# Graph network kernel: in the three edge passes by source, 32 of 392 gathered tiles come from TensorE as products of one-hots with the table in SBUF

## The chip, the cores and the metric

The kernel runs on one core of one Trainium2 chip. The metric is the device time of one execution in microseconds, the median of three runs; lower is better. The engines are named as in the profile: PE is TensorE (PEld its weight loads), DVE is VectorE, ACT is ScalarE, POOL is GpSimd, SP is SyncE.

## What is computed

Four graph blocks run one after the other on 3125 nodes with 256 features and 50000 edges (sorted by destination), each followed by a residual sum and a layer norm. The change is in the last block, which has three layers of this form:

```python
def _L3_gnn_ref(x, src, dst, thetas, phis, gammas, betas):
    for l in range(thetas.shape[0]):
        xi = x[src]
        xj = x[dst]
        e = jax.nn.relu((xj - xi) @ thetas[l].T + xi @ phis[l].T)
        agg = jax.ops.segment_max(e, src, num_segments=N)
        agg = jnp.where(agg < -1e+30, 0.0, agg)
        mu = agg.mean(axis=0)
        var = agg.var(axis=0)
        x = jax.nn.relu((agg - mu) * jax.lax.rsqrt(var + BN_EPS) * gammas[l] + betas[l])
    return x
```

## The kernel before, in words

The relu and the term of xi are the same for all edges of one source node, so they move out of the maximum. What is left by edge is a row of the node table x @ theta (3125 rows of 256 fp32, 1 KB each, in HBM as `T`), chosen by the edge's destination. `BYSRC` holds these row numbers with the edges ordered by source. The maximum over the edges of one source is a chain: each of the 128 partitions walks 392 edges one after the other, and `mask` (LOWE) is 0 where the edge has the same source as the one before it and a large negative number where a new source begins.

**An edge pass** (`edge_pass`, passes e0 to e7; e5, e6 and e7 are the ones by source) walks 392 tiles of 128 edges in 98 groups of GT = 4 tiles:

- POOL issues one indirect DMA for each tile (L1287): 128 rows of the table go to one tile slot of `G` in WORK, which has slots for SETS = 6 groups. Ahead of group g (from 6 on) it waits until the chain is through group g - 6.
- DVE runs the chain: one `scalar_tensor_tensor` of 128x256 fp32 for each tile (`link`, L1336), out = max(out of the tile before + mask, gathered tile), ahead of a group's first link a wait for that group's gathers and for a free output slot (OB = 4 groups).
- SP stores each finished group of four output tiles to HBM (`edge_results`, L1270, 512 KB).
- In e6 and e7 the own term of the node (x @ (phi - theta)) is computed beside it: in each of the first 25 groups PE makes one tile of 128 nodes with two matmuls (L1543) and ACT moves it into `C` (L1551). In e5 `C` is there already.

The node table is also in SBUF during these passes: it is written into `AGG` (25 tiles of 128 nodes) and stored from there to HBM, before e5 by the products n6, before e6 and e7 by the batch norm.

**A batch norm** (`batch_norm`, bn0 to bn2) follows each of the three passes. POOL gathers the 25 tiles of chain ends (L1370), DVE mends chains that cross partitions (L1006), PE turns each tile and adds the own term on the way (L1393, L1394), ACT writes the turned tile, with the relu, into `YT` (L1421), which lies in `YBASE`. DVE takes the statistics (L1452), ACT scales (L1429), PE multiplies by the next theta (L1410), DVE copies into `AGG` (L1483), SP stores the table. The passes and stages are separated by barriers.

The order of the work on each engine is the order in which the code is written; `pipelined(total, unroll, eng, *steps)` calls each step's function for group s + lead in step s, step by step. A wait stops everything behind it on its engine.

## Time and profile before

| | us |
|---|---|
| median of 3 runs (lowest, highest) | 4953.31 (4953.1, 4954.34) |
| the profiled execution, its own time | 4953.84 |
| its span in the trace | 4952.1 |
| PE, DVE, ACT, POOL busy in the span | 1536.7, 3038.0, 1030.4, 3312.7 |

The span begins with the first instruction and ends with the last; the difference to the time lies around it. The busy time of a matmul is modelled, as matmuls are pipelined. An fp32 matmul shows as two records of PE, so 100 records are 50 matmuls of the code. The clock PEclk is a share of 2.4 GHz: 0.5 is the lower of TensorE's two levels (1.2 GHz), 1.0 the upper, and numbers between are a mean over time.

### The profile page before, as it was taken

How to read it: one execution, taken by the hardware profiler on the slowest of the kernel's cores; microseconds unless marked ns; L12 is line 12 of the kernel's file. 1: busy time of each engine (PE TensorE's matmuls, PEld its weight loads, DVE VectorE, ACT ScalarE, POOL GpSimd, SP SyncE). 2: the span in 40 equal slices, each digit the busy share in tenths (PEclk: the TensorE clock that was granted, in tenths of full speed). 3: DMA queues.
4: the chain of work that ended last, by engine and by line, in shares of the span. 5: the costliest groups of instructions: out<-in, count | busy, mean ns of one | idle time of the engine just before them, and what ended most of it. 6: DMA issues, size and time to landing. Idle time of an engine off the chain costs nothing. (4 is left out here: it accounts for less than half of the span.)

```text
span 4952.1 us, 34938 instructions
## 1 busy us (share of the span) xinstructions
PE 1536.7 (31%) x7148; PEld 1042.4 (21%) x7148; DVE 3038.0 (61%) x9035; ACT 1030.4 (21%) x2614; POOL 3312.7 (67%) x3435
## 2 busy tenths in 40 slices
PE   6221075556655565444620001400006000330004
PEld 5110053334433343111310001300005000230003
DVE  5897565566565668999868888633334333433335
ACT  3333334443444432000121111200002000110002
POOL 3777747776577755777657774177775777657774
PEclk8555575556655577666665555755558555665556
DMA  2766636665466634666446664166654666456663
GB/s 87 231 194 222 209 121 208 208 208 179 153 206 210 207 105 135 205 204 205 149 136 221 218 222 135 59 206 205 206 188 139 204 204 208 150 177 204 206 203 120
DMA packets 319655, 898.09 MB, mean 181 GB/s; under 512 B 75371, under 2 KB 111576, under 8 KB 319320
## 3 DMA queue, kind: packets, MB, share of 16 engines
q0 software_dynamic: 161760, 439.40, 31.9%
q1 hardware_dynamic: 157688, 456.53, 24.6%
q14 instruction: 151, 1.24, 0.1%
q8 instruction: 56, 0.92, 0.1%
HBM read 449.86 MB, written 445.80 MB: 181 GB/s over the span
## 5 line engine op out<-in xcount | busy, mean ns | idle before, releaser
L1287 POOL DMA_INDIRECT WORK<-table,SRCI x1568 | 1510.7, 963 | 641.7 <-issue 512.7
L1287 POOL DMA_INDIRECT WORK<-table,BYSRC x1176 | 1145.9, 974 | 562.3 <-issue 437.8
L1336 DVE SCALAR_TENSOR_TENSOR WORK<-WORK,LOWE 128x256 f32<-128x256 f32 x1564 | 762.8, 488 | 965.2 <-DMA WORK<-table,BYSRC 893.1
L1336 DVE SCALAR_TENSOR_TENSOR WORK<-WORK,NST,e_mv 128x256 f32<-128x256 f32 x1173 | 562.9, 480 | 499.6 <-ACT e_mv L1306 256.6
L1306 ACT ACTIVATE e_mv<-WORK,WE 128x256 f32<-128x256 f32 x1176 | 491.3, 463 | 831.2 <-DMA WORK<-table,SRCI 793.0
L990 PE MATMUL bn_ps<-ident,WORK 128*128 128x128 f32 x6 | 2.0, 434 | 1489.9 <-PEq L148 1489.9
L1641 POOL DMA_INDIRECT WORK<-table_attention,SRCI x392 | 373.4, 953 | 119.4 <-issue 118.8
L990 PEld LDWEIGHTS bn_ps<-ident,WORK 128*128 128x128 f32 x6 | 0.9, 203 | 1491.0 <-issue 1491.0
L1418 ACT ACTIVATE WORK<-bn_ps 128x256 f32<-128x256 f32 x3 | 1.1, 383 | 1495.2 <-PE bn_ps L1001 1495.2
L961 PE MATMUL e_hi<-ARENA 128*128 128x392 bf16 x392 | 188.4, 481 | 254.7 <-DVE ARENA L947 254.7
L897 PE MATMUL e_rb<-ARENA 98*128 98x128 bf16 x392 | 114.8, 293 | 443.7 <-ACT ARENA L913 443.7
L899 PE MATMUL e_ra<-ARENA 98*128 98x32 f32 x784 | 249.0, 411 | 0.0
L899 PEld LDWEIGHTS e_ra<-ARENA 98*128 98x128 f32 x784 | 196.2, 310 | 45.8
L897 PEld LDWEIGHTS e_rb<-ARENA 98*128 98x128 bf16 x392 | 95.8, 244 | 461.5 <-ACT ARENA L913 461.5
L961 PE MATMUL e_lo<-ARENA 128*128 128x392 bf16 x392 | 192.7, 492 | 0.0
L1766 DVE SCALAR_TENSOR_TENSOR WORK<-WORK,NST,att_g 128x256 f32<-128x256 f32 x343 | 164.9, 481 | 21.2 <-DVE att_g L1749 10.4
L1801 PE MATMUL comb<-ident,WORK 128*8 128x128 f32 x1 | 0.4, 372 | 527.7 <-PEq L148 527.7
L1144 PE MATMUL n_x<-WORK 128*128 128x256 f32 x200 | 72.2, 452 | 206.7 <-DVE WORK L1061 198.3
L887 PE MATMUL e_rt<-identb,ARENA 128*98 128x128 bf16 x392 | 132.5, 338 | 12.3 <-DVE ARENA L263 12.3
L946 DVE TENSOR_SCALAR ARENA<-iota_b,ARENA 128x128 bf16<-128x128 bf16 x392 | 128.9, 329 | 0.0
L945 DVE TENSOR_SCALAR ARENA<-iota_h,ARENA 128x392 bf16<-128x392 f16 x392 | 128.4, 327 | 0.2 <-DVEq L938 0.2
L961 PEld LDWEIGHTS e_hi<-ARENA 128*128 128x128 bf16 x392 | 49.4, 126 | 364.9 <-DVE ARENA L947 323.3
(355 smaller groups left out, 4379.1 us busy)
## 6 DMA issues: line engine op xcount, KB each, us to landing
edge_results<-WORK SPq DMA_DIRECT2D x686, 512.0 KB, 3.2
edge_results_attention<-WORK SPq DMA_DIRECT2D x98, 544.0 KB, 3.2
WORK<-table,SRCI POOLq DMA_INDIRECT x1568, 3.0
table<-ARENA SPq DMA_DIRECT2D x35, 640.0 KB, 3.2
WORK<-table,BYSRC POOLq DMA_INDIRECT x1176, 3.0
WORK<-table_attention,SRCI POOLq DMA_INDIRECT x392, 3.1
table_attention<-ARENA SPq DMA_DIRECT2D x5, 660.0 KB
X<-in_x SPq DMA_DIRECT2D x4, 640.0 KB
```

Of the source, the lines that this page charges most:

```text
L887: eng.transpose(turned_hot[0:HI, 0, n * P:(n + 1) * P], rank_hi[:, b, n, :], identb[:, :])
L897: eng.matmul(pb[:, cols], rank_t[0:HI, b, 0, cols], rank_t[0:HI, b, 0, cols], start=True, stop=False)
L899: last = eng.matmul(pa[:, n * LO:(n + 1) * LO], rank_tf[0:HI, b, cols], HIST[0:HI, ds((k + first) * RB + n, 1), :].rearrange("p o l -> p ( ...
L945: eng.tensor_scalar(oh_place[:, b, n, :], iota_h[:, :], place_hi[:, ds(t, 1)], None, ALU.is_equal)
L946: eng.tensor_scalar(oh_pay[:, b, n, 0, :], iota_b[:, :], place_lo[:, ds(t, 1)], pay_hi[:, ds(t, 1)], ALU.is_equal, ALU.mult)
L961: last = eng.matmul(sums[d][:, :], oh_pay[:, q % 2, n, d, :], oh_place[:, q % 2, n, :], start=False, stop=False)
L1144: eng.matmul(xps[:, t % 2, 0:D], SEL[:, slot, :], CARRY if crossing else ENDS, start=True, stop=True).then_inc(crossed, 1)
L1287: eng.indirect_dma_start(G[:, q * GT + k, 0:D], None, T, bass.IndirectOffsetOnAxis(ap=index[:, t:t + 1], axis=0)).then_inc(got[q].sem, 16)
L1306: last = eng.activation(bank[:, k * D:(k + 1) * D], G[:, first + k, 0:D], ACT.Copy, scale=WE[:, ds(g * GT + (2 * h + k), 1)])
L1336: eng.scalar_tensor_tensor(O[:, q % OB, k, :], behind, mask[:, ds(g * GT + k, 1)], here, op0, op1).then_inc(linked, 1)
L1641: eng.indirect_dma_start(G[:, q * GT + k, :], None, T2, bass.IndirectOffsetOnAxis(ap=SRCI[:, t:t + 1], axis=0)).then_inc(got[q].sem, 16)
L1766: eng.scalar_tensor_tensor(OA[:, i, t, 0:D], OA[:, i, t - 1, 0:D] if t else scaled_row, NST[:, ds(b * BT + t, 1)], here, ALU.mult, ALU.add ...
```

## The change

In e5, e6 and e7 the last tile of 32 of the 98 groups (`PICKS`: groups 0, 4, 7, 10, ... 92, 95, mostly every third) is no longer gathered. PE computes it: with the table in `AGG`, the tile is the sum over the 25 node tiles of (one-hot of nodes by edges) times (128 nodes x 256 features), 25 fp32 matmuls that accumulate in one PSUM bank. For this

- DVE writes a diagonal matrix of the 128 edges' row numbers (`lay_out`, 7 groups ahead), PE multiplies it by ones, so that each partition has all 128 row numbers (`spread_nodes`), and DVE compares them with each partition's own node numbers in five instructions of 128x640 (`one_hots`, 5 groups ahead), five node tiles each;
- PE then runs `pick`: first the spreading matmul of the *next* pick, then for each of the five pieces a wait for its one-hots and five matmuls. There are two buffers of one-hots and four PSUM banks of results. The own term of the group comes behind it on PE;
- the chain's fourth link of such a group waits for the result and reads it from PSUM;
- POOL issues 360 gathers in a pass, not 392, and the counts that the chain waits for follow (`dmas`).

The one-hots lie in `YBASE` (`hot_rows`), so the turned tiles of the batch norm move from `YT` to `CT`, a view of the own term's buffer `C`: ACT writes the turned tile over the own term that it was added to, and the later reads go by `CT[:, t, k, :]`. The own term of e6 and e7 overwrites its own input there. In the unweighted passes the PSUM tensor `mv` is no longer reserved.

```diff
-        def edge_pass(name, index, ops, mask, weighted, beside=nothing_beside):
+        def edge_pass(name, index, ops, mask, weighted, beside=nothing_beside, picks=()):
             op0, op1 = ops
             U = 2 * SETS
+            pick_of = {g: i for i, g in enumerate(picks)}
+            CH, BITS = 5, NT // 5
+            hot_rows, diag, node_of, key = carve(YBASE, ((2, NT, P), F32), ((2, P), F32), ((NG,), F32), ((NT,), F32))
+
+            def dmas(g):
+
+                return sum(GT - (k in pick_of) for k in range(g % SETS, g + 1, SETS))
...
-                        for k in range(GT):
+                        for k in range(GT - (g in pick_of)):
...
+                    def spread_nodes(i):
+
+                        if i < len(picks):
+                            eng.wait_ge(laid, i + 1)
+                            if i >= 2:
+                                eng.wait_ge(hots, (i - 1) * BITS)
+                            eng.matmul(rows_ps[:, i % 2, 0:P], ones[:, :], diag[:, i % 2, :], start=True, stop=True).then_inc(spread, 1)
+
+                    def pick(g, q, turn):
+                        if g not in pick_of:
+                            return
+                        i = pick_of[g]
+                        if i == 0:
+                            spread_nodes(0)
+                        spread_nodes(i + 1)
+                        if i >= 4:
+                            eng.wait_ge(linked, (picks[i - 4] + 1) * GT + 8)
+                        for c in range(BITS):
+                            eng.wait_ge(hots, i * BITS + c + 1)
+                            for j in range(c * CH, (c + 1) * CH):
+                                n = P if j < NT - 1 else LAST
+                                last = eng.matmul(made_ps[:, i % 4, 0:D], hot_rows[0:n, i % 2, j, :], AGG[0:n, j, :], start=j == 0, stop=j == NT - 1)
+                            last.then_inc(used, 1)
...
+                                if k == GT - 1 and g in pick_of:
+                                    eng.wait_ge(used, (pick_of[g] + 1) * BITS)
+                                    here = made_ps[:, pick_of[g] % 4, 0:D]
...
+                    def lay_out(g, q, turn):
+                        if g in pick_of:
+                            i = pick_of[g]
+                            if i >= 2:
+                                eng.wait_ge(spread, i - 1)
+                            eng.tensor_scalar(diag[:, i % 2, :], ident[:, :], node_of[:, g:g + 1], None, ALU.mult).then_inc(laid, 1)
+
+                    def one_hots(g, q, turn):
+                        if g in pick_of:
+                            i = pick_of[g]
+                            eng.wait_ge(spread, i + 1)
+                            for c in range(BITS):
+                                if i >= 2:
+                                    eng.wait_ge(used, (i - 2) * BITS + c + 1)
+                                at = slice(c * CH, (c + 1) * CH)
+                                eng.tensor_tensor(hot_rows[:, i % 2, at, :], rows_ps[:, i % 2, 0:P].unsqueeze(1).broadcast_to([P, CH, P]),
+                                                  key[:, at].unsqueeze(2).broadcast_to([P, CH, P]), ALU.is_equal).then_inc(hots, 1)
...
+                    picking = [(lay_out, 7), (one_hots, 5)] if picks else []
...
-        YT = YBASE[:, 0:2 * NP].rearrange("p (k n) -> p k n", k=2)
+        CT = C[:, :, 0:D].rearrange("p t (k n) -> p t k n", k=2)
...
-                        eng.activation(YT[:, :, t * P:(t + 1) * P], tps[:, t % 2, 0:D].rearrange("p (k n) -> p k n", k=2),
-                                       ACT.Relu).then_inc(evicted, 1)
+                        eng.activation(C[:, t, 0:D], tps[:, t % 2, 0:D], ACT.Relu).then_inc(evicted, 1)
...
+        PICKS = [g for g in range(NG) if g * 32 // NG != (g - 1) * 32 // NG]
```

On PE, at the start of e6 (behind the barrier after bn0), there stood before the own terms alone, 50 matmuls in one row:

```order
L1290 UNCONDITIONAL_BRANCH
L1543 MATMUL e_own<-TURNED,ARENA 128x256 x50
L148 UNCONDITIONAL_BRANCH
```

Now the picks stand among them; `e_pr` is the spreading, `e_pm` the 25 matmuls of a pick:

```order
L1304 UNCONDITIONAL_BRANCH
L1312 MATMUL e_pr<-ARENA,ones 128x128 x2
L1327 MATMUL e_pm<-ARENA 128x256 x25
L1607 MATMUL e_own<-TURNED,ARENA 128x256 x8
L1312 MATMUL e_pr<-ARENA,ones 128x128
L1327 MATMUL e_pm<-ARENA 128x256 x25
L1607 MATMUL e_own<-TURNED,ARENA 128x256 x6
L1312 MATMUL e_pr<-ARENA,ones 128x128
L1327 MATMUL e_pm<-ARENA 128x256 x25
```

What moved: each own term now stands behind the pick of its group, six own matmuls (three groups) between two picks.

On DVE, at the start of e5, a copy and 391 links stood in one row before. Now, with the links of a picked tile as those that also read `e_pm`:

```order
L1385 TENSOR_SCALAR ARENA<-ident,ARENA 128x128
L1395 TENSOR_TENSOR ARENA<-e_pr,ARENA 128x640 x5
L1385 TENSOR_SCALAR ARENA<-ident,ARENA 128x128
L1395 TENSOR_TENSOR ARENA<-e_pr,ARENA 128x640 x5
L1385 TENSOR_SCALAR ARENA<-ident,ARENA 128x128
L1374 COPY WORK<-WORK 128x256
L1378 SCALAR_TENSOR_TENSOR WORK<-WORK,LOWE 128x256 x2
L1378 SCALAR_TENSOR_TENSOR WORK<-WORK,LOWE,e_pm 128x256
L1378 SCALAR_TENSOR_TENSOR WORK<-WORK,LOWE 128x256 x4
L1395 TENSOR_TENSOR ARENA<-e_pr,ARENA 128x640 x5
L1378 SCALAR_TENSOR_TENSOR WORK<-WORK,LOWE 128x256 x4
L1385 TENSOR_SCALAR ARENA<-ident,ARENA 128x128
```

What moved: two picks' one-hots stand ahead of the first link, and from then on five compares stand ahead of a group's links once in three groups.

On POOL, one pass by source before and now:

```order
-L1287 DMA WORK<-table,BYSRC 128x256 x392
-L148 UNCONDITIONAL_BRANCH
-L136 UNCONDITIONAL_BRANCH
-L142 ISA
-L1365 UNCONDITIONAL_BRANCH
-L1370 DMA ARENA<-edge_results,end_src 128x256 x25
+L1291 UNCONDITIONAL_BRANCH
+L1301 DMA WORK<-table,BYSRC 128x256 x360
```

What changed there is the number of gathers; nothing is put among them.

## Rows read from the trace of the kernel before

**Rows 1.** Page, parts 1 to 3: busy time, 40 slices, DMA queues.

```profile
PE 1536.7 (31%) x7148; PEld 1042.4 (21%) x7148; DVE 3038.0 (61%) x9035; ACT 1030.4 (21%) x2614; POOL 3312.7 (67%) x3435
...
q0 software_dynamic: 161760, 439.40, 31.9%
q1 hardware_dynamic: 157688, 456.53, 24.6%
```

**Rows 2.** Windows by stage (e5, bn0, e6, bn1, e7, bn2); columns in the first row.

```profile
core 0: us, PE busy (x) PEld busy (x) DVE busy (x) ACT busy (x) POOL busy (x), PEclk, DMA share, GB/s
3190.00:3700.00 510.00, 0.00 (x0) 0.00 (x0) 190.85 (x392) 0.00 (x0) 381.74 (x392) 0.50 0.63 202
3700.00:3776.00 76.00, 62.53 (x354) 55.15 (x354) 37.27 (x98) 18.39 (x37) 23.62 (x25) 0.87 0.29 94
3776.00:4283.00 507.00, 23.51 (x100) 20.10 (x100) 191.02 (x392) 9.58 (x25) 381.89 (x392) 0.52 0.63 202
4360.50:4867.00 506.50, 23.16 (x100) 19.75 (x98) 190.70 (x392) 9.58 (x25) 382.31 (x392) 0.52 0.63 202
```

**Rows 3.** Timeline of POOL in e5: first gather, its end, then bn0.

```profile
3194.36 0.94 POOL L1287 DMA_INDIRECT WORK<-table,BYSRC  x1 [121.11 <-PEq L148]
3195.61 0.95 POOL L1287 DMA_INDIRECT WORK<-table,BYSRC  x1 [0.30 <-issue]
...
3694.07 1.15 POOL L1287 DMA_INDIRECT WORK<-table,BYSRC  x1 [0.30 <-issue]
3704.74 0.94 POOL L1370 DMA_INDIRECT ARENA<-edge_results,end_src  x1 [9.53 <-POOLq L148]
```

**Rows 4.** Groups by line in e6 (3776 to 4280): busy, mean ns, idle before.

```profile
L1287 POOL DMA_INDIRECT WORK<-table,BYSRC x392 | 381.9, 974 | 160.9 <-issue 160.3 <-DVE WORK L1336 0.6
L1336 DVE SCALAR_TENSOR_TENSOR WORK<-WORK,LOWE 128x256 f32<-128x256 f32 x387 | 188.8, 488 | 305.0 <-DMA WORK<-table,BYSRC 294.6
```

**Rows 5.** Timeline of DVE in e5: its first links and its last.

```profile
3200.88 0.29 DVE L1332 COPY WORK<-WORK 128x256 f32<-128x256 f32 x1 [11.08 <-DMA WORK<-table,BYSRC]
3201.20 1.52 DVE L1336 SCALAR_TENSOR_TENSOR WORK<-WORK,LOWE 128x256 f32<-128x256 f32 x3
3207.04 2.06 DVE L1336 SCALAR_TENSOR_TENSOR WORK<-WORK,LOWE 128x256 f32<-128x256 f32 x4 [4.31 <-DMA WORK<-table,BYSRC]
...
3697.69 2.04 DVE L1336 SCALAR_TENSOR_TENSOR WORK<-WORK,LOWE 128x256 f32<-128x256 f32 x4 [2.77 <-DMA WORK<-table,BYSRC]
```

**Rows 6.** Timelines of PE: own terms of e6; bn0's first and a later pair.

```profile
3776.67 23.51 PE L1543 MATMUL e_own<-TURNED,ARENA 128*128 128x256 f32 x100 [4.15 <-PEq L148]
...
3706.70 2.07 PE L1384 MATMUL bn_ps<-WORK 128*128 128x256 f32 x4 [0.47 <-ACT WORK L1418]
...
3713.61 0.39 PE L1393 MATMUL bn_t<-ident,ARENA 128*128 128x128 f32 x2
3713.83 0.39 PE L1394 MATMUL bn_t<-ident,ARENA 128*128 128x128 f32 x2
```

**Rows 7.** Timeline of ACT in e6: the own terms, one per two matmuls.

```profile
3778.15 0.38 ACT L1551 ACTIVATE ARENA<-e_own 128x256 f32<-128x256 f32 x1 [23.68 <-PE e_own L1543]
3779.86 0.38 ACT L1551 ACTIVATE ARENA<-e_own 128x256 f32<-128x256 f32 x1 [1.32 <-PE e_own L1543]
3781.22 0.38 ACT L1551 ACTIVATE ARENA<-e_own 128x256 f32<-128x256 f32 x1 [0.98 <-PE e_own L1543]
3782.08 0.38 ACT L1551 ACTIVATE ARENA<-e_own 128x256 f32<-128x256 f32 x1 [0.48 <-PE e_own L1543]
...
3799.35 0.38 ACT L1551 ACTIVATE ARENA<-e_own 128x256 f32<-128x256 f32 x1 [0.48 <-PE e_own L1543]
```

**Rows 8.** Groups by line, shapes apart, whole span: DVE instructions nearest to the new ones.

```profile
L1749 DVE TENSOR_TENSOR att_g<-WORK,att_p 128x512 f32<-128x512 f32 x196 | 125.0, 682 | 0.0
L1735 DVE TENSOR_TENSOR ARENA<-WORK,att_p 128x256 f32<-128x256 f32 x48 | 19.8, 413 | 0.0
L1446 DVE TENSOR_SCALAR WORK<-iota_b,KJ 128x128 f32<-128x128 bf16 x75 | 21.8, 308 | 0.0
```

**Rows 9.** Groups by line and the window of e3, a pass with DVE nearly full.

```profile
L1287 POOL DMA_INDIRECT WORK<-table,SRCI x392 | 383.7, 979 | 159.9 <-issue 119.1 <-ACTq L148 40.8
L946 DVE TENSOR_SCALAR ARENA<-iota_b,ARENA 128x128 bf16<-128x128 bf16 x389 | 128.0, 329 | 0.0
...
1910.00:2411.00 501.00, 242.76 (x775) 91.47 (x776) 460.08 (x1564) 0.00 (x0) 382.19 (x391) 0.64 0.64 203
```

**Rows 10.** Timeline of ACT in bn0: one turned tile, then the scaling.

```profile
3712.93 0.38 ACT L1421 ACTIVATE ARENA<-bn_t 128x256 f32<-128x256 f32 x1 [1.87 <-PE bn_t L1394]
...
3746.25 8.22 ACT L1429 ACTIVATE ARENA<-ARENA,BF 128x640 f32<-128x640 f32 x10 [0.88 <-DVEq L1479]
```

More of the change, by code:

```diff
@@ L1256, in edge_pass @@
                 moved, linked = (st.sem(n) for n in ("moved", "linked"))
-                mv = st.stack.enter_context(nc.psum_tensor(f"{name}_mv", [P, 4, 2 * D], F32))
+                if weighted:
+                    mv = st.stack.enter_context(nc.psum_tensor(f"{name}_mv", [P, 4, 2 * D], F32))
+                if picks:
+                    keyed, laid, spread, hots, used = (st.sem(n) for n in ("keyed", "laid", "spread", "hots", "used"))
+                    rows_ps = st.stack.enter_context(nc.psum_tensor(f"{name}_pr", [P, 2, 512], F32))
+                    made_ps = st.stack.enter_context(nc.psum_tensor(f"{name}_pm", [P, 4, 512], F32))
                 side = beside(st, name)
@@ L1291, in _ @@
                 def _(eng):
+                    def spread_nodes(i):
[19 more added lines that the diff above has]
+                            last.then_inc(used, 1)
                     early, late = beside_on("tensor", eng)
-                    if early or late:
-                        pipelined(NG, U, eng, *early, *late, flat=flat)
+                    steps = [*early, *([(pick, 0)] if picks else []), *late]
+                    if steps:
+                        pipelined(NG, U, eng, *steps, flat=flat)
                     if "tensor_end" in side:
@@ L1336, in link @@
                             eng.scalar_tensor_tensor(O[:, q % OB, k, :], behind, mask[:, ds(g * GT + k, 1)], here, op0, op1).then_inc(linked, 1)
+                    def lay_out(g, q, turn):
[14 more added lines that the diff above has]
+                                                  key[:, at].unsqueeze(2).broadcast_to([P, CH, P]), ALU.is_equal).then_inc(hots, 1)
+                    if picks:
+                        eng.tensor_copy(node_of[:, :], index.rearrange("p (g k) -> p g k", k=GT)[:, :, GT - 1]).then_inc(keyed, 1)
+                        eng.tensor_scalar(key[:, :], iota_b[:, 0:NT], float(P), iota_p[:, 0:1], ALU.mult, ALU.add).then_inc(keyed, 1)
+                        eng.wait_ge(keyed, 2)
+                    picking = [(lay_out, 7), (one_hots, 5)] if picks else []
                     early, late = beside_on("vector", eng)
-                    pipelined(NG, U, eng, *early, (link, 0), *late, flat=flat, head=0 if flat else U)
+                    pipelined(NG, U, eng, *early, *picking, (link, 0), *late, flat=flat, head=0 if flat else U)
                     if "vector_end" in side:
@@ L1342, in edge_pass @@
             for q in range(SETS):
-                got[q].close(GT * ((NG - q + SETS - 1) // SETS))
-        YT = YBASE[:, 0:2 * NP].rearrange("p (k n) -> p k n", k=2)
+                got[q].close(dmas(NG - 1 - (NG - 1 - q) % SETS))
+        CT = C[:, :, 0:D].rearrange("p t (k n) -> p t k n", k=2)
         BNS, BMV, BF = sb("BNS", [P, 2, 7, 6]), sb("BMV", [P, 2, 2]), sb("BF", [P, 2, 2])
@@ L1402, in _ @@
                     for t in range(NT):
-                        nodes = slice(t * P, (t + 1) * P)
                         if t % u == 0:
@@ L1409, in _ @@
                             if w1 is not None:
-                                last = eng.matmul(ps[:, t % 4, 0:D], YT[:, k, nodes], w1[:, k, :], start=k == 0, stop=k == 1)
+                                last = eng.matmul(ps[:, t % 4, 0:D], CT[:, t, k, :], w1[:, k, :], start=k == 0, stop=k == 1)
                             else:
-                                last = eng.transpose(ps[:, t % 4, k * P:(k + 1) * P], YT[:, k, nodes], ident[:, :])
+                                last = eng.transpose(ps[:, t % 4, k * P:(k + 1) * P], CT[:, t, k, :], ident[:, :])
                         last.then_inc(made, 1)
@@ L1426, in _ @@
                     for c in range(NT // u):
-                        nodes = slice(c * u * P, (c + 1) * u * P)
                         for k in range(2):
-                            eng.activation(YT[:, k, nodes], YT[:, k, nodes], ACT.Relu, bias=BF[:, k, 1:2], scale=BF[:, k, 0:1]).then_inc(normed, 1)
+                            tiles = CT[:, c * u:(c + 1) * u, k, :]
+                            eng.activation(tiles, tiles, ACT.Relu, bias=BF[:, k, 1:2], scale=BF[:, k, 0:1]).then_inc(normed, 1)
                     if w1 is None:
@@ L1451, in sums @@
                         for k in range(2):
-                            c.inc(eng.bn_stats(BNS[:, k, j, :], YT[:, k, 4 * j * P:min((4 * j + 4) * P, N)]))
+                            c.inc(eng.bn_stats(BNS[:, k, j, :], CT[:, 4 * j:4 * j + 4, k, :] if j < 6 else CT[:, NT - 1, k, 0:LAST]))
                     eng.wait_ge(ends_turned, 1)
@@ L1529, in batch_norm, with own_term_beside @@
                 g.close(u)
-        def own_term_beside(layer):
+        def own_term_beside(w):
             def beside(st, name):
@@ L1542, in multiply @@
                             for k in range(2):
-                                last = eng.matmul(own[:, g % 2, 0:D], YT[:, k, g * P:(g + 1) * P], DF3[:, layer, k, :], start=k == 0, stop=k == 1)
+                                last = eng.matmul(own[:, g % 2, 0:D], CT[:, g, k, :], w[:, k, :], start=k == 0, stop=k == 1)
                             last.then_inc(made, 1)
@@ L1916, in flow_l3 @@
             for l in range(LAYERS):
-                edge_pass(f"e{5 + l}", BYSRC, (ALU.add, ALU.max), LOWE, False, own_term_beside(l) if l else nothing_beside)
+                edge_pass(f"e{5 + l}", BYSRC, (ALU.add, ALU.max), LOWE, False, own_term_beside(DF3[:, l]) if l else nothing_beside, picks=PICKS)
                 if l < LAYERS - 1:
```

2 lines of the change are left out of this document (1 added, 1 removed).

## The prediction, made before the changed kernel had run

> **What bounds the kernel now.** I read the busy shares first: over the whole span POOL leads with 67%, DVE has 61%, PE 31%, and the two DMA queues together take 57% of the 16 engines [rows 1]. No engine is full as a mean, so the stages must be read one by one. The windows show that e5, e6 and e7 are alike: about 506 us, in which DVE is busy 191 us, PE 0 to 24 us, and POOL 382 us with 392 gathers, while the DMA engines are at 0.63 [rows 2]. POOL's own timeline says what sets this length: it starts a gather at 3194.36, the next at 3195.61, with 0.30 us of pure issue time in between and no wait, and so on to the last one, which ends at 3695.22 [rows 3]. The 392 gathers take 500.86 us, 1.278 us each; the shortest period is 1.25 us. In e6 the wait of a gather for the chain sums to 0.6 us [rows 4]. DVE on the other side waits for gathers before nearly every group (295 us in e6 [rows 4]), and its last four links start 2.5 us after POOL's last gather and end at 3699.73 [rows 5]. So a pass is POOL's issue time plus a tail of 4.5 us of landing and last links, plus the store and the barrier up to 3704.74 [rows 3]. Whoever shortens POOL's queue by a gather shortens the pass by its period, until something else becomes later than POOL.
>
> **What the change removes.** 32 gathers in each of three passes, 96 in all. By the mean period that is 96 x 1.278 = 122.7 us, by the shortest period 96 x 1.25 = 120.0 us: some gathers show 1.15 us in place of 0.95, and whether fewer of these are met is open. I take 121 us, between the two. POOL is then done after 360 gathers, 460 us a pass, or 14.4 us for each of the 32 picks. Everything new must fit into 14.4 us per pick.
>
> **What it adds on PE.** One pick is 25 fp32 matmuls of 128x256. The own terms have the same size: behind the first three, ACT gets one term of two matmuls each 0.864 us (3782.08 to 3799.35 is 20 times that) [rows 7], so 0.432 us per matmul and 10.8 us for 25. That is at 2.4 GHz; bn0's first two, at 1.2 GHz, take 2.07 us, about twice as much [rows 6]. The spreading matmul of 128x128 is two records of 0.22 us start to start for the pair [rows 6]. A pick is then 11.0 us of 14.4, or 32 x 11.0 = 353 us of 460. In e6 and e7 the first 25 groups also have the own terms: 8 picks (88.3 us) and 25 x 0.864 = 21.6 us make 110 us, in which POOL issues 92 gathers, 117.6 us. Both fit, the second with 7.6 us to spare.
>
> **Does PE keep its clock?** Before, PE was idle for 500 us ahead of bn0 and stood at 1.2 GHz; the mean clock of e5 is 0.50, that of bn0, where PE works almost without a pause, 0.87 [rows 2]. The 25 own terms begin cold and need 23.51 us where 21.6 would do, so a cold start costs 1.9 us [rows 6]; in bn0, with pauses at its start, the upper level is there some 6 us after 3706.70, which by half the speed costs 2.9 us at most [rows 6]. If each pick had to start cold it would take 12.9 to 13.9 us, still below 14.4 and with next to no idle time left, in which the clock would hardly fall. So I expect PE at the upper level for most of the passes, and no bound by it outside the first 25 groups of e6 and e7.
>
> **What it adds on DVE.** A compare of 128x640 with one PSUM and one SBUF input does not occur before. Its nearest rows are multiplications of the same kind: 413 ns at 256 elements, 682 ns at 512 [rows 8]; the line through both gives 817 ns at 640, five are 4.1 us. A lower bound is the slope alone, 0.67 us; an upper one, if the broadcast of both inputs halved the rate, 1.5 us. The nearest in kind decides: 0.82. The diagonal is a tensor_scalar of 128x128, 0.31 us [rows 8]. Per pick DVE has 12.25 links at 0.51 us (four in 2.04 [rows 5]), 6.3 us, and 4.4 us of new work: 10.7 of 14.4. The link of a picked tile is no longer behind a gather but behind PE. These instructions stand in DVE's queue ahead of the links of a group, whose results POOL waits for only six groups later: a block of 4.1 us delays the links by up to that, and POOL is 28 us (22 gathers) ahead. So they cost nothing as long as that lead is there. Without it each pick would cost its 4.4 us less DVE's wait of about 2.8 us per group, which is again about nothing.
>
> **The start of a pass** is where the lead could go. The first link of a picked tile needs: two small copies and the diagonal, about 1 us; the spreading, about 1 us; the compares, 4.1 us, with PE starting behind the diagonal of the third pick; 25 matmuls from cold, 13.7 us. The result is there some 20 us after the start, when the first three tiles came at 6.5 us [rows 3, 5]. POOL needs group 0's slots only after 22 gathers, 27.5 us. Group 4's result follows 11 to 14.5 us later (four own terms are in between in e6 and e7), about 34 us, and POOL needs it after 37 gathers, at 47 us. It fits with 7 us at the first and 13 us at the second.
>
> **The rest.** In the batch norms ACT writes a turned tile in one piece, not two, and reads for the scaling with a step between tiles; a tile takes 0.38 us, ten scalings 8.22 us [rows 10], and I see no reason for either to change. bn_stats, the matmuls and the copies have the same sizes. PSUM that is reserved or not costs nothing. The tail of a pass has no pick: the last is in group 95, and groups 96 and 97 follow. I put all this at 0, within 1 us a stage.
>
> **DVE against POOL.** More DVE work could slow the gathers' issue. e3 is the row for this: there DVE is busy 460 of 501 us, with three tensor_scalars on SBUF for each tile, and a gather takes 979 ns, not the 974 of e6 [rows 4, 9]. 360 gathers x 5 ns are 1.8 us a pass, and DVE after the change is less busy than that. I take 0 to 2 us. The Trainium skill, page "SBUF — State Buffer", section "Who interferes with whom", says that a tensor_scalar in a mode that takes both ports locks GpSimd out for its whole length, which a tensor_tensor with one SBUF input does not. By that rule the 96 diagonals would each be able to hold POOL 0.31 us, 30 us in all, and the sum would be 4863; e3's 979 ns speak against it.
>
> **The sum.** The profiled execution took 4953.84 us (span 4952.1), 0.5 us above the median. 4953.84 - 121 = 4832.8; from the median 4832.
>
> **Rivals.**
>
> *PE late in places, 0.12.* Each pick starts cold (13.9 us). In e6 and e7 the first 25 groups then ask for 8 x 13.9 + 21.6 = 133 us of PE in 118 us. It is 15 us behind on top of its start, the chain follows, POOL's lead is used up, and 5 to 9 us a pass come through. For it: PE idles 3 us a pick once it is ahead. 4832 + 15 = 4847.
>
> *PE becomes the bound and the kernel slower, 0.06.* This is the case on the other side. It decides where a pick takes more than 501 / 32 = 15.6 us, a mean of 0.62 us per matmul, which is 43% of them at 1.2 GHz. e3 shows that a PE working in bursts has a mean clock of 0.64 [rows 9]. At that clock a matmul is 0.432 / 0.64 = 0.675 us, a pick 17.2 us, e5 takes 556 us and e6 and e7 up to 34 more for the own terms: 4953 + 55 + 2 x 88 = about 5185; all at 1.2 GHz it would be some 5650. Against it: a PE that is the bound never pauses, and without a pause it was at the upper level in bn0 and in the own terms.
>
> *Gathers slowed by DVE's diagonals, 0.05:* 4832 + 30 = 4862, worked out above.
>
> *DVE becomes the bound, 0.03.* At 1.5 us a compare it has 6.3 + 0.3 + 7.5 = 14.1 us a pick, just inside; with waits 14.7, 10 us a pass: 4862.
>
> *The change does not do what it says, 0.02:* the time between gathers is not POOL's own but is paced by what the DMA engines take. Then fewer gathers would bring only part. For it: the DMA share of 0.63; against it the constant 0.30 us between gathers and the same 1.25 us in bn0, at a share of 0.29 [rows 2, 3]. About 4950.
>
> *My forecast, 0.72:* 4832, by itself 4824 to 4841.
>
> **How the numbers follow.** Likeliest 4832. From 4822 (all three passes at the mean period, and up to 3 us a pass from fewer long gathers) to 4866 holds the forecast, the late PE and the two cases at 4862, together 0.92; the upper end is kept there because the costs at the start of a pass and of the compares are bounds and not rows. 0.2% is 10 us, about what a measurement of this kernel can tell from no change. Faster by more than that: 0.72 + 0.12 + 0.05 + 0.03 = 0.92. Slower: 0.06. Within: 0.02.
>
> **What would show it.** Right: 360 gathers in 458 to 462 us in each pass, still 0.30 us apart without waits; PE's 25 records of a pick in about 11 us and a clock above 0.85 in the passes; compares near 0.82 us; DVE waiting for gathers, not for `e_pm`; the batch norms as long as before. Wrong: a POOL that waits for the chain, links that wait for `e_pm` pick after pick, PE records twice as long in the middle of a pass, gathers with a mean above 1.0 us.

## The result, and the profile after

| | before | after |
|---|---|---|
| median (lowest to highest, executions) | 4955.8 us (4953.1 to 4959.36, 8) | 4823.17 us (4817.49 to 4827.44, 8) |
| ratio, 95% interval | | 0.973 (0.972 to 0.9741) |
| profiled execution, its span | 4953.84, 4952.1 | 4826.75, 4825.0 |

The change makes the kernel 2.7% faster. Applied to the 4953.31 us of the start, the ratio gives 4819.6 us (4814.6 to 4825.0). The forecast was 4832 with a range from 4822: the gain is 133 us where 121 were expected, and the time lies 2.4 us below the range. The interval of the ratio reaches across that edge, so the miss is small; what it consists of is worked out below.

The page of after: engines with busy time, share and instructions (answers to [rows 1]), and two of the costliest groups.

```profile
PE 2715.1 (56%) x12140; PEld 2008.1 (42%) x12140; DVE 3407.2 (71%) x9617; ACT 1030.4 (21%) x2614; POOL 3214.7 (67%) x3339
...
L1301 POOL DMA_INDIRECT WORK<-table,BYSRC x1080 | 1045.9, 968 | 536.8 <-issue 370.5
...
L1395 DVE TENSOR_TENSOR ARENA<-e_pr,ARENA 128x640 f32<-128x640 f32 x480 | 359.1, 813 | 43.2 <-PE e_pr L1312 43.2
```

Windows of after: e5, bn0, e6, e7 (answers to [rows 2]).

```profile
core 0: us, PE busy (x) PEld busy (x) DVE busy (x) ACT busy (x) POOL busy (x), PEclk, DMA share, GB/s
3200.00:3662.00 462.00, 387.69 (x1664) 321.17 (x1664) 312.90 (x584) 0.00 (x0) 348.38 (x360) 0.92 0.65 213
3662.00:3739.00 77.00, 62.63 (x354) 55.30 (x354) 38.02 (x102) 18.40 (x37) 23.70 (x25) 0.88 0.29 93
3739.00:4202.00 463.00, 401.95 (x1764) 335.11 (x1764) 312.98 (x584) 9.57 (x25) 348.97 (x360) 0.94 0.65 212
4278.40:4741.00 462.60, 402.80 (x1764) 335.72 (x1764) 313.53 (x584) 9.57 (x25) 348.55 (x360) 0.94 0.65 213
```

Timeline of POOL in e5 of after: the first two gathers, the last one, and bn0's first (answers to [rows 3]).

```profile
3200.17 0.94 POOL L1301 DMA_INDIRECT WORK<-table,BYSRC  x1 [125.73 <-ACTq L148]
3201.42 0.95 POOL L1301 DMA_INDIRECT WORK<-table,BYSRC  x1 [0.31 <-issue]
...
3656.82 1.09 POOL L1301 DMA_INDIRECT WORK<-table,BYSRC  x1 [0.30 <-issue]
3666.39 0.95 POOL L1435 DMA_INDIRECT ARENA<-edge_results,end_src  x1 [8.48 <-POOLq L148]
```

PE and DVE are much busier in the passes, POOL less. A pass, from the start of its first gather to the end of its last, takes 457.74 us (3200.17 to 3657.91) where it took 500.86, and the step from there to bn0's first gather is 8.48 us where it was 9.52. All three passes alike, the gap between the spans comes apart so:

| part of the span | before | after | difference |
|---|---|---|---|
| gathers of e5, e6, e7 | 500.86 + 500.98 + 501.42 | 457.74 + 458.33 + 457.93 | -129.3 |
| steps into bn0, bn1, bn2 | 9.52 + 9.52 + 9.61 | 8.48 + 8.80 + 8.41 | -3.0 |
| start of the program to e5's first gather | 3194.4 | 3200.2 | +5.8 |
| the rest | | | -0.7 |

The third line is in code that the change does not touch (below). The first two, with the rest, make 133.0 us, close to what the executions' ratio says (133.8). In the passes, 96 gathers at 1.25 us are 120.0 of the 129.3 us. The remaining 9.3 us come from the gathers that stayed: 1176 of them took 33.3 us more than 1.25 each, 1080 take 24.0 us more.

Groups by line in e6 of after (answers to [rows 4]); behind the mean, the idle time ahead of them and what ended it.

```profile
L1301 POOL DMA_INDIRECT WORK<-table,BYSRC x360 | 349.0, 969 | 151.1 <-issue 138.9 <-DVE WORK L1378 12.2
L1378 DVE SCALAR_TENSOR_TENSOR WORK<-WORK,LOWE 128x256 f32<-128x256 f32 x359 | 174.6, 486 | 104.9 <-DMA WORK<-table,BYSRC 90.4 <-issue 2.8
L1378 DVE SCALAR_TENSOR_TENSOR WORK<-WORK,LOWE,e_pm 128x256 f32<-128x256 f32 x32 | 15.4, 480 | 24.5 <-PE e_pm L1327 22.3
L1385 DVE TENSOR_SCALAR ARENA<-ident,ARENA 128x128 f32<-128x128 f32 x32 | 10.4, 325 | 0.0
```

Its waits in e6: the waiting engine and line, what it waited for, us in total, times, the longest.

```profile
DVE WORK L1378 <- DMA WORK<-table,BYSRC: 90.4, 44, 5.0
PE e_pr L1312 <- DVE ARENA L1385: 42.3, 17, 6.2
DVE WORK L1378 <- PE e_pm L1327: 22.3, 11, 8.0
DVE ARENA L1395 <- PE e_pr L1312: 20.7, 10, 2.5
POOL WORK L1301 <- DVE WORK L1378: 12.2, 40, 0.3
```

POOL's 12.2 us for the chain are 40 times 0.3, the same 0.30 us that every gather has in front of it: POOL never really waits. DVE still waits mostly for gathers. The mean gather of e6 fell from 974 to 969 ns although DVE now does two thirds more.

### The profile page after: what moved, and what is told of

Its sections match the earlier page's. It is cut to its first block and busy times, and to the rows that moved or that the text cites. A ratio compares the mean times of both kernels' runs of the same rounds, so it can differ in the third digit from the quotient of the medians.

```text
span 4825.0 us, 45770 instructions
## 1 busy us (share of the span) xinstructions
PE 2715.1 (56%) x12140; PEld 2008.1 (42%) x12140; DVE 3407.2 (71%) x9617; ACT 1030.4 (21%) x2614; POOL 3214.7 (67%) x3339
## 5 line engine op out<-in xcount | busy, mean ns | idle before, releaser
L1301 POOL DMA_INDIRECT WORK<-table,BYSRC x1080 | 1045.9, 968 | 536.8 <-issue 370.5
L1327 PE MATMUL e_pm<-ARENA 128*128 128x256 f32 (+1 forms) x4800 | 1115.0, 392 | 0.0
L1327 PEld LDWEIGHTS e_pm<-ARENA 128*128 128x128 f32 (+1 forms) x4800 | 929.6, 197 | 159.6 <-issue 32.2
L1378 DVE SCALAR_TENSOR_TENSOR WORK<-WORK,LOWE 128x256 f32<-128x256 f32 x1468 | 714.7, 487 | 385.0 <-DMA WORK<-table,BYSRC 300.1
L1395 DVE TENSOR_TENSOR ARENA<-e_pr,ARENA 128x640 f32<-128x640 f32 x480 | 359.1, 813 | 43.2 <-PE e_pr L1312 43.2
L961 PE MATMUL e_hi<-ARENA 128*128 128x392 bf16 x392 | 205.9, 525 | 228.3 <-DVE ARENA L947 228.3
L961 PE MATMUL e_lo<-ARENA 128*128 128x392 bf16 x392 | 208.4, 532 | 0.0
L778 PE MATMUL e_hd<-ARENA 128*98 128x32 bf16 x392 | 41.5, 245 | 214.6 <-DVE ARENA L730 214.6
```

Of the source, the lines that this page charges most:

```text
L778: last = eng.matmul(hd[0:HI, 0:LO], dhi[:, g % 2, k, :], dlo[:, g % 2, k, :], start=g == 0 and k == 0, stop=g == groups - 1 and k == DB - 1)
L961: last = eng.matmul(sums[d][:, :], oh_pay[:, q % 2, n, d, :], oh_place[:, q % 2, n, :], start=False, stop=False)
L1301: eng.indirect_dma_start(G[:, q * GT + k, 0:D], None, T, bass.IndirectOffsetOnAxis(ap=index[:, t:t + 1], axis=0)).then_inc(got[q].sem, 16)
L1327: last = eng.matmul(made_ps[:, i % 4, 0:D], hot_rows[0:n, i % 2, j, :], AGG[0:n, j, :], start=j == 0, stop=j == NT - 1)
L1378: eng.scalar_tensor_tensor(O[:, q % OB, k, :], behind, mask[:, ds(g * GT + k, 1)], here, op0, op1).then_inc(linked, 1)
L1395: eng.tensor_tensor(hot_rows[:, i % 2, at, :], rows_ps[:, i % 2, 0:P].unsqueeze(1).broadcast_to([P, CH, P]), key[:, at].unsqueeze(2).broad ...
```

## Which gathers are long

Most gathers show 0.94 or 0.95 us, some 1.1 to 1.2. Two stretches of e5 of after, POOL and then DVE (each row: start, duration, line, names; x4 is four instructions on end):

```profile
3246.22 0.95 POOL L1301 DMA_INDIRECT WORK<-table,BYSRC  x1 [0.30 <-issue]
3247.47 1.20 POOL L1301 DMA_INDIRECT WORK<-table,BYSRC  x1 [0.30 <-DVE WORK L1378]
...
3250.22 1.21 POOL L1301 DMA_INDIRECT WORK<-table,BYSRC  x1 [0.30 <-issue]
```

```profile
3242.88 3.00 DVE L1395 TENSOR_TENSOR ARENA<-e_pr,ARENA 128x640 f32<-128x640 f32 x4
3245.81 2.03 DVE L1378 SCALAR_TENSOR_TENSOR WORK<-WORK,LOWE 128x256 f32<-128x256 f32 x4
...
3249.08 2.05 DVE L1378 SCALAR_TENSOR_TENSOR WORK<-WORK,LOWE 128x256 f32<-128x256 f32 x4 [1.04 <-DMA WORK<-table,BYSRC]
```

The long gathers at 3247.47 and 3250.22 run beside links (DVE to 3247.84, and 3249.08 to 3251.13), the one at 3246.22 does too and is not long. The same laid over each other for whole passes, "long" being over 1.00 us, and an overlap of 0.05 us or less counted as none:

| e5 / e6 / e7 | gathers in a pass | long | long among those beside no link |
|---|---|---|---|
| before | 392 | 58 / 57 / 61 | 0 of 182 / 179 / 183 |
| after | 360 | 50 / 53 / 46 | 0 of 85 / 86 / 90 that met compares alone |

In these passes no gather is long unless a link runs beside it, and of those that meet one about a quarter are. A link reads three things, and both large ones, the tile and the chain's own result, lie in SBUF. The link of a picked tile reads the tile from PSUM: 30 gathers of after meet such a link and no other, and none of them is long. A compare reads one input from PSUM and one from SBUF. The Trainium skill, page "SBUF — State Buffer", section "Who interferes with whom", says that a DVE instruction with two SBUF inputs contends with a GpSimd instruction that reads SBUF, and one with at most one SBUF input, outside the modes with two ports, does not. The trace agrees: links lengthen a gather from 0.95 us to 1.2, compares do not. The diagonals, for which the prediction had set out the part of that section on two ports as a rival, ran by themselves beside 13 gathers of after, and none of the 13 is long.

Which of the gathers beside a link become long is a matter of the moment, and the traces show a good part of it. Where one link follows another without a pause and starts 0.25 to 0.40 us after a gather's own start, that gather is long: 136 of 136 in before (of its 176 long ones) and 99 of 99 in after (of 149). Where the link at that moment is the first after a pause of DVE, none of 7 in before and none of 56 in after is long. So whatever shifts the links against the gathers changes the number of long gathers.

## Experiments

The theory at this point: (A) the new work costs nothing, the removed gathers bring their 1.25 us each, and the rest of the gain is that fewer of the gathers that stay are long. The rivals: (B) the new layout (turned tiles in the own term's buffer) brings part of the gain; (C) PE's being at work shortens the gathers or the step into the batch norm; (D) the excess over 1.25 us is POOL's own and has nothing to do with links.

**e1_layout**: all of the change but no tile from PE.

```diff
-        PICKS = [g for g in range(NG) if g * 32 // NG != (g - 1) * 32 // NG]
+        PICKS = ()
```

> The changed kernel with no picks: all 392 tiles are gathered, only the turned tiles lie in the own term's buffer. Theory A (the gain is POOL's shorter queue): as the kernel before, 4953 within 5 us, batch norms as long as before. Theory B (the new place of the turned tiles brings a part): 5 to 12 us below the kernel before, in shorter batch norms.

Measured: 4955.43 us (10 executions), ratio to before 1.0005 (0.9995 to 1.0016). The passes take 500.57, 501.3 and 501.58 us, the steps 9.52 to 9.61. Rival B is out: the layout costs nothing and brings nothing.

**e2_gathers_only**: the kernel before with 32 gathers less in each pass, and nothing in their place. The fourth link of those groups takes the third tile a second time, so DVE does as many links as before and the picked edges are left out of the result.

```diff
-                        for k in range(GT):
+                        for k in range(GT - (g in less)):
...
-                                here = G[:, q % SETS * GT + k, 0:D]
+                                here = G[:, q % SETS * GT + k - (k == GT - 1 and g in less), 0:D]
```

> The kernel before with the same 32 gathers less per pass and nothing in their place: the fourth link of such a group takes the third tile again, so those edges' rows are left out. PE does nothing new. Theory A: a pass has 360 gathers in about 460 us and the 9.5 us from the last gather to the batch norm's first stay, since PE is idle as before; 4955 less 122, about 4833. If the shorter step into the batch norm comes from the smaller number of gathers and not from PE's being busy, it is 8.5 us here too. If the long gathers fall only because the links read PSUM, their share stays at that of before, 0.15.

Measured: 4815.07 us (4 executions), 0.9714 (0.9698 to 0.973), 18 us under what was expected. The passes take 457.26, 456.16 and 456.27 us: 45, 38 and 38 gathers are long. Together they are 133.6 us shorter than before's, where the change's are 129.3 us shorter. So the whole unforeseen gain of the passes comes with the missing gathers, without any of PE's work, and held against this run the change's new work costs 4.3 us in its three passes. The shorter step is here too: 8.71, 8.28 and 8.40 us. PE is idle in these passes, so rival C is out. Groups by line in e6 of e2, to be held against after's 969:

```profile
L1290 POOL DMA_INDIRECT WORK<-table,BYSRC x360 | 346.8, 963 | 150.8 <-issue 138.0 <-DVE WORK L1339 12.8
```

**e3_work_only**: the change with all of PE's and DVE's work, and all 392 gathers as well.

```diff
-                        for k in range(GT - (g in pick_of)):
+                        for k in range(GT):
```

> The changed kernel with all 392 gathers kept and all new work of PE and DVE done and used: what the new work costs by itself. Theory A: nothing; a pass is not above the 500.9 us of before, rather 3 us below it as one link in twelve no longer reads two SBUF tensors, and the step into the batch norm is 8.5 us in place of 9.5; about 4943. Theory C (the new DVE work slows the gathers, and the removed gathers hide that): passes of 503 us or more, 4960 or more.

Measured: 4945.73 us (10 executions), 0.9978 (0.9968 to 0.9988). The passes take 497.7, 498.92 and 499.15 us with 48, 54 and 57 long gathers; the steps are 9.61 and 9.62, as before. With 392 gathers the new work makes the passes 7.5 us shorter together (159 long gathers for 176); with 360, after against e2, it makes them 4.3 us longer (149 for 121). In both comparisons 32 links a pass stop reading two SBUF tensors, so their number alone does not settle how many gathers are long. The new work also shifts the links, and the moment counts, as shown above. Part A of the theory, that the new work costs nothing, is therefore right only to within these few us, and their sign depends on what else is in the pass. The shorter step into the batch norm goes with the missing gathers, not with the work.

**e4_hots_twice**: each compare of every pick is made twice, the first time into a spare place in `TURNED`. It asks how much room DVE has.

```diff
+                                eng.tensor_tensor(spare[:, m % 4], rows_ps[:, i % 2, 0:P].unsqueeze(1).broadcast_to([P, CH, P]),
+                                                  key[:, at].unsqueeze(2).broadcast_to([P, CH, P]), ALU.is_equal).then_inc(again, 1)
```

> The changed kernel with each compare of 128x640 done twice, the first time into a spare place: 4.1 us more of DVE per pick, 15 us where a pick has 14.3. Theory A: DVE, not POOL, sets the pass; 32 x 15 = 480 us or a little less as copies overlap, 15 to 22 us more in each pass, 4865 to 4890. If DVE had more room than I count: 4823 as the changed kernel.

Measured: 4830.96 us (4 executions), 0.9744 (0.9728 to 0.976): the ratios are 7 us apart from after's, where 42 to 67 were expected. The error is mine and instructive. I had priced DVE by durations, 10 compares at 0.817 us. One behind the other they start every 0.73 us. Timeline of DVE in e5 of after:

```profile
3409.19 3.74 DVE L1395 TENSOR_TENSOR ARENA<-e_pr,ARENA 128x640 f32<-128x640 f32 x5
```

Five end 3.74 us after the first has begun (four times 0.73, and the 0.81 of the last); the ten of e4 end after 7.4 us. A pick is then 6.2 us of links, 0.3 of diagonal and 7.4 of compares, 13.9 us of the 14.3 that POOL takes, and just fits. The window of e6 of e4, the links' wait for gathers and the gathers themselves:

```profile
3745.00:4211.00 466.00, 395.24 (x1764) 330.24 (x1764) 426.77 (x744) 9.57 (x25) 351.90 (x360) 0.96 0.64 211
```

```profile
L1379 DVE SCALAR_TENSOR_TENSOR WORK<-WORK,LOWE 128x256 f32<-128x256 f32 x355 | 172.3, 485 | 25.1 <-DMA WORK<-table,BYSRC 11.5
```

```profile
L1302 POOL DMA_INDIRECT WORK<-table,BYSRC x360 | 351.9, 977 | 149.1 <-issue 139.0 <-DVE WORK L1379 10.1
```

DVE is busy 427 of 466 us and waits 11.5 us for gathers where after waits 90.4, and still it is not the bound: in no pass of e4 does POOL pause for more than 0.31 us ahead of a gather. The passes, 462.46, 461.25 and 460.43 us, are 2.5 to 4.7 us longer than after's, 10.1 us together, and all of it is in longer gathers, 185 over 1.00 us where 149 were: the mean in e6 is 977 ns, not 969. The added compares read no second input from SBUF and no gather of e4 is long beside compares alone; what is left to them is that they shift the links.

**e5_psum_links**: the kernel before, but ACT, idle in e5 to e7, copies each gathered tile into PSUM (as the weighted passes do with their scaling) and the link reads it there. All 392 gathers stay. By A the long gathers disappear; by D they stay.

```diff
-                edge_pass(f"e{5 + l}", BYSRC, (ALU.add, ALU.max), LOWE, False, own_term_beside(l) if l else nothing_beside)
+                edge_pass(f"e{5 + l}", BYSRC, (ALU.add, ALU.max), LOWE, True, own_term_beside(l) if l else nothing_beside, scaled=False)
```

> The kernel before, with ACT copying each gathered tile of e5, e6 and e7 to PSUM (as the weighted passes do, without the factor), so that a link reads one SBUF tensor and one PSUM tensor and no longer two of SBUF. Theory A (a gather is long, 1.15 in place of 0.95 us, where it meets a link with two SBUF inputs): long gathers fall from 58 to 10 to 30 a pass as in e0 to e2, a pass from 501 to about 495.5 us, 4939 in all. Rival (any DVE instruction running at that moment does it, or the phase alone): 55 to 60 long ones stay, 4955 or a little more for the copies at the end of a pass.

Measured: 4921.13 us (4 executions), 0.9931 (0.9911 to 0.9951). The passes take 489.86, 489.91 and 489.93 us, 1.25 us a gather. All gathers of the three passes, seen by their line: shortest, median, longest duration in ns, first and last start.

```profile
L1287 POOL DMA_INDIRECT WORK<-table,BYSRC x1176: 942/947/962, 3197.3 to 4829.2; - x196
```

The longest of 1176 is 962 ns. With the same number of gathers, links and gathered bytes, one input moved from SBUF to PSUM takes the whole excess away, 33.6 us of passes. Nor is it that the copies merely shift the links to a harmless moment: 125 gathers here have a link that follows another and starts 0.25 to 0.40 us into them, and none is long. Rival D is out, and the part of the theory on long gathers stands by an edit of its own.

**e6_picks16, e7_picks36, e8_picks40**: the number of picks, with one number changed.

```diff
-        PICKS = [g for g in range(NG) if g * 32 // NG != (g - 1) * 32 // NG]
+        PICKS = [g for g in range(NG) if g * 36 // NG != (g - 1) * 36 // NG]
```

> The changed kernel with 16 picks in place of 32. Theory A: 376 gathers in about 479.5 us a pass; 16 picks bring half the gain: 4889 within 5 us. The 1 us of the step into the batch norm comes only if it goes with the number of gathers; if it is there at 360 alone and not here, its cause lies elsewhere.

> The changed kernel with 36 picks. PE has 11.4 us for a pick, 411 us in e5 and 433 with the own terms, POOL 356 gathers, 453 us. Theory A: POOL still sets the pass, 12 gathers less in all are 15 us: 4808. Rival (PE is the bound already): no gain, 4823 or more.

> The changed kernel with 40 picks: PE needs 40 x 11.4 + 7 = 463 us in e5 and 22 more in e6 and e7, POOL would need 352 x 1.272 = 448. Theory A (a pass is the longer of the two): 463, 485, 485 us in place of 458, so about 4823 + 59 = 4880, with POOL waiting for the chain and the links for PE. Rival (PE still has room): 4795.

Measured:

| picks | time, ratio to before | e5 / e6 / e7 | steps into bn |
|---|---|---|---|
| 16 | 4891.4, 0.9865 (0.9848 to 0.9882) | 479.4 / 481.31 / 481.51 | 8.8 |
| 36 | 4825.45, 0.9735 (0.9718 to 0.9751) | 453.24 / 460.51 / 462.68 | 8.75 |
| 40 | 4881.54, 0.9846 (0.9827 to 0.9866) | 453.73 / 475.78 / 475.51 | 15.3 to 16.1 |

16 came out as expected in time. So did 40, with PE as the bound and its clock at 0.99 to 1.00; the gathers of its passes are done 9 us earlier than the 463 and 485 us expected, but the last link then ends 11.4 to 12.2 us behind the last gather and not 4.5, which is in the longer steps. 36 was expected at 4808 and brings nothing over 32: e5 is shorter by 4.5 us, as it should be, e6 and e7 are longer. Timeline of PE in e6 of e7_picks36, with the own terms beside the picks:

```profile
3762.90 2.86 PE L1607 MATMUL e_own<-TURNED,ARENA 128*128 128x256 f32 x12
3765.59 0.38 PE L1312 MATMUL e_pr<-ARENA,ones 128*128 128x128 f32 x2
3765.81 11.15 PE L1327 MATMUL e_pm<-ARENA 128*128 128x256 f32 x50
3776.89 2.86 PE L1607 MATMUL e_own<-TURNED,ARENA 128*128 128x256 f32 x12
```

A round of a pick and three own terms is 14.0 us of PE without a pause, while POOL needs 11 x 1.25 = 13.75 us for the 11 gathers that are left in three groups. Where a pick comes after two groups it is worse: 13.1 us of PE against 8.75. So the forecast's "both fit" for the first 25 groups was true for 32 picks with little to spare, and is false for 36: POOL waits 7.0 us for the chain in e6 and again in e7.

**e9_spread36**: 36 picks, but the own terms no longer in each of the first 25 groups: they go to groups 1, 4, 7, ... 73, between the picks.

```diff
-                        if g < NT:
+                        if g % 3 == 1 and g // 3 < NT:
+                            g //= 3
```

> 36 picks, and the own terms of e6 and e7 made in every third group (1, 4, 7, ... 73) and not in the first 25. Theory A (36 picks brought nothing because PE has 11.4 us of picks and 2.6 us of own terms per 2.7 groups early in e6 and e7): e6 and e7 take about 454 us as e5 did, 15 us less in all than with own terms early, 4808. Rival (36 picks are too many wherever the own terms stand): 4823.

Measured: 4812.19 us (5 executions), 0.9704 (0.9691 to 0.9718), e6 and e7 455.14 and 455.9 us. The own terms' place was the bound of e7_picks36.

**e10_psum_picks32**: the change, with e5_psum_links' copies on top. The copies and the results of the picks get two PSUM buffers each.

```diff
-                    made_ps = st.stack.enter_context(nc.psum_tensor(f"{name}_pm", [P, 4, 512], F32))
+                    made_ps = st.stack.enter_context(nc.psum_tensor(f"{name}_pm", [P, 2, 512], F32))
...
-                            for k in range(2):
+                            for k in range(2 - (h == 1 and g in pick_of)):
```

> The changed kernel, 32 picks, with ACT copying the gathered tiles to PSUM for the links (two PSUM banks for it, and two in place of four for the picks' results). Theory A (a gather is long only where it meets a link with two SBUF inputs): no long gathers, 360 x 1.25 = 450 us a pass, 24 us below the changed kernel, 4799. Rival (with PE and DVE this full the shorter lead shows): 4805 to 4825, with waits of POOL for the chain.

Measured: 4798.99 us (5 executions), 0.9679 (0.9666 to 0.9693). The passes take 449.63, 449.75 and 449.66 us, 1.249 us a gather; one gather of the 1080 is over 1.0 us.

```profile
L1301 POOL DMA_INDIRECT WORK<-table,BYSRC x1080: 940/946/1010, 3199.6 to 4708.6; - x180
```

**e11_best34** and **e12_best36**: e10 with e9's place for the own terms, and 34 or 36 picks.

> Both, with 34 picks and own terms in every third group: 358 x 1.25 = 447.5 us a pass, 4792. PE needs 34 x 11.4 + 22 + 8 = 418 us.

> Both, with 36 picks: POOL 356 x 1.25 = 445 us, PE 36 x 11.4 + 22 + 8 = 441 us. If both fit, 4785; if the two bars being so near costs waits, 4792 or more, not better than 34 picks.

Measured: 4798.68 us, 0.9672 (0.9658 to 0.9685), with 34; **4785.15 us, 0.9644 (0.9631 to 0.9658)**, with 36, the best of all. With 36 the expected 4785 was met; 34 was expected at 4792 and is no faster than the 32 picks of e10. The passes take 447.3 and 444.7 us, all as 358 and 356 times 1.249. The passes of the two lie 7.6 us apart as expected, their medians 13.5; in the profiles the stretch ahead of e5 is 4.8 us longer in e11 than in e12 (below).

## Why the prediction came out as it did

- **What bounds the kernel, and that fewer gathers shorten it:** as said. The rival that DMA engines pace the gathers is out: e2, with nothing but fewer gathers, brings more than their 120 us, and in after the DMA share is 0.65 at the same 0.30 us between gathers. The gathers stay 0.30 us apart without a wait, 360 in 457.7 to 458.3 us, at the lower edge of the 458 to 462 that were named.
- **The step that failed: the term "what the change removes".** It was taken at 121 us and measured 129.3. Its two bounds, 1.25 and 1.278 us for each removed gather, held the gathers that stay at the mean that they had. The prediction left open whether fewer long ones would be met, and allowed up to 3 us a pass for it only at the low end of the range, 131.7 us in all; with the next term that was just passed. The removal alone is worth 133.6 us (run e2): 120 for the gathers removed, 13.6 because the excess of those that stay over 1.25 us falls from 33.3 to 19.8. The new work puts 4.3 us back, which leaves the excess at 24.0. The runs e5 and e10 show that the excess comes from links with two SBUF inputs. That its size goes with the moment the counts bear out: gathers with a link following another 0.25 to 0.40 us into them, all long, are 136 in before, 86 in e2, 99 in after. With 15 gathers in four groups or 11 in three, links and gathers no longer meet at the same moment group after group; that this is how the removal shifts them is argued. The other moments that make a gather long were not sorted out: e4 has 80 of this kind among its 185.
- **The step into the batch norm, counted at 0, gave 3.0 us.** SP stores the last group, waits for it and then for the other engines. Its waits there, first before's, then after's:

```profile
SPq L1275 <- DMA edge_results<-WORK: 2.2, 1, 2.2
SPq L148 <- PEq L148: 1.4, 1, 1.4
```

```profile
SPq L1289 <- DMA edge_results<-WORK: 2.2, 1, 2.2
SPq L148 <- PEq L148: 0.2, 1, 0.2
```

  The store's wait is the same; PE's sequencer comes to the barrier over a microsecond earlier. In front of bn0 SP waits for it 0.9 to 1.4 us in the four kernels with all 392 gathers (before, e1, e3, e5) and 0.2 us in the ten with fewer, whether PE works in the pass (e3) or not (e2). So it goes with the number of gathers. Why is not settled.
- **PE:** forecast 11.0 us a pick; measured 11.4 from start to start on end, 0.443 us a matmul. Behind pauses of 2 to 6 us, 11 of the 32 picks of e5 take 12.3 to 13.3 us for their 25 matmuls instead of 11.15; one of them:

```profile
3219.13 11.15 PE L1327 MATMUL e_pm<-ARENA 128*128 128x256 f32 x50
...
3401.46 0.80 PE L1312 MATMUL e_pr<-ARENA,ones 128*128 128x128 f32 x2 [3.02 <-DVE ARENA L1385]
3402.05 12.37 PE L1327 MATMUL e_pm<-ARENA 128*128 128x256 f32 x50
```

  The granted clock of the passes is 0.92 to 0.94, above the 0.85 that was named: near the upper level of 2.4 GHz. The first pick ended at 3218.9, 18.7 us after the pass had begun, where 20 were worked out. Rival "PE late in places" did not happen at 32 picks; e6 and e7 of e7_picks36 are what it looks like, and e8_picks40 is PE as the bound.
- **DVE:** a compare has a duration of 813 ns (forecast 817), but costs 0.73 on end. The diagonal is 325 ns (0.31). The links wait 22.3 us in e6 for `e_pm`, all hidden by POOL's lead.
- **DVE against POOL:** 0 to 2 us a pass were to be lost. Against the run e2, which has the same gathers and none of the new work, after loses 0.5, 2.2 and 1.7 us, so the size was about right; with 392 gathers the same work spares 2 to 3 us a pass (run e3). The reason given was not the right one, so that the size fits is luck. The row taken for it, the pass e3 of before with 979 ns a gather [rows 9], was read as the price of a busy DVE. Of its 104 long gathers 56 meet a link, which has two SBUF inputs there as well. 47 of the others, of 1.03 to 1.05 us, meet only the three tensor_scalars made for each tile. One of them, POOL and then DVE:

```profile
2008.90 1.04 POOL L1287 DMA_INDIRECT WORK<-table,SRCI  x1 [0.30 <-issue]
```

```profile
2009.27 0.30 DVE L947 TENSOR_SCALAR ARENA<-iota_b,ARENA 128x128 bf16<-128x128 bf16 x1
2010.19 2.08 DVE L1336 SCALAR_TENSOR_TENSOR WORK<-WORK,LOWE 128x256 f32<-128x256 f32 x4 [0.62 <-issue]
```

  So 979 ns did not speak against a tensor_scalar's holding POOL up, as the prediction had it: 16-bit ones do so in that pass, by some 0.1 us. The rival by the diagonals (4862) is refuted by another row: in e10 91 gathers run beside one of these fp32 tensor_scalars of 128x128, and one gather in all is over 1.0 us, of 1010 ns.
- **The stretch ahead of e5**, the same code in all, moved by more than some of these terms. From POOL's last gather of the attention stage to e5's first it takes 121.1 us before and 125.7 after; 119.3 to 122.1 in the profiles of the three others without picks (e1, e2, e5), and 121.2 to 131.0 in those with. The difference lies in PE's matmuls `comb_x`: from their last to e5's first gather it is 129.9 to 130.9 us in all fourteen profiles, but of their 100 records 54 are over 0.3 us long before, 60 after and 69 in e6_picks16, at a granted clock of 0.74 before (3040 to 3060) and 0.61 after (3044 to 3064). DVE waits for them 5.0, 9.0 and 15.6 us. So more of this work runs at the lower level; why the clock rises later there is open. That is why the sum is made here by passes and not by spans.

## What to carry to other kernels

A removed instruction of a queue that bounds is worth its period, and what its going does to those that stay: where the mean duration is above the shortest, find which neighbour makes some long before you take the mean as fixed. Here the cheapest gain was in no part of the change: an idle ACT that moves one input of the links to PSUM gives 34 us by itself and about 25 on top of the change. Work that reads only one input from SBUF can still cost a few us where it shifts the instructions that read two. When work is shifted to an idle engine, look for the tightest stretch, not the mean: 36 picks had room over the pass and none in the first 25 groups. And price instructions that stand on end by their starts, not their durations.

## What the runs showed of the hardware

- With the links of e5_psum_links, which read one large input from PSUM, an indirect gather of 128 rows of 1 KB costs POOL 1.25 us on the mean of 1176: 0.947 and 0.30 between two. Beside a link with two SBUF inputs about a quarter take up to 1.2 us instead of 0.947 (58 of 210 in e5 of before).
- A link that follows another and starts 0.25 to 0.40 us into a gather makes it long whenever both large inputs are in SBUF (1042 of 1042 in the ten kernels of this kind) and never when one is in PSUM (0 of 422 in the runs e5, e10, e11 and e12).
- Other instructions do it too. In the passes e1 and e2 of before, whose links read PSUM, 25 and 29 gathers are long, each of them beside a tensor_tensor of two bf16 SBUF inputs (L263). The pass e3 of [rows 9] has 106 long gathers of 392 and takes 502.7 us in the profile of e11; as nearly half of those in before meet tensor_scalars and no link, moving its tiles to PSUM would be expected to take away only a part, and was not tried.
- Compares of 128x640 fp32, both inputs broadcast, one in PSUM: 813 ns each, one every 0.73 us.
- PE in bursts of 50 records with pauses of 3 to 6 us has a mean clock of 0.92, against 0.64 in a pass where its work comes in short pieces [rows 9].
